# Scatter, tile loads and gathers of a routed feed-forward reordered, and one sum moved to GpSimd

### What is the reference?

```python
h = _layernorm(x, axis=-1) * (1 + ca) + sa
x = x + ga * _L0_attn_ref(h, L0_attn_inter_palace_weight)
h = _layernorm(x, axis=-1) * (1 + cb) + sb
...
shared = jax.nn.relu(xt @ sW1 + sb1) @ sW2 + sb2
top_p, top_i = jax.lax.top_k(probs, K)              # K = 3
cw = cw.at[jnp.arange(n)[:, None], top_i].set(top_p)
h = jax.nn.relu(jnp.einsum('nd,edh->neh', xt, eW1) + eb1)   # E = 15
ye = jnp.einsum('neh,ehd->ned', h, eW2) + eb2
routed = jnp.einsum('ned,ne->nd', ye, cw)
return (shared + routed).reshape(b, l, d)
```

### What was edited?

The ranking and the weight splits move to earlier units and the third stage's routing to later ones. SyncE waits for the scatter before it issues any tile weight. GpSimd's gathers wait until all eight chunks of gating rows are loaded; to allow that, every chunk has a buffer and a semaphore of its own, and the chunks of the last stage are issued right behind the last tile store. The gathers no longer add: each of the three results of a token has its own buffer, all twelve of stage 0 come first, and nothing waits between them. The sum of stage 0 (two additions, the gate, the residual) is made by GpSimd after the last gather is issued, that of stage 1 by VectorE in two parts, the first in the loop over the jobs at job 30; before, VectorE made the sum of stage 0 at job 22. The last stage's routing weights are turned at the end of the tile stage instead of at job 5.

```diff
--- before.py
+++ after.py
@@ -82,10 +82,10 @@
 BIAS_UNIT = 18
 SECOND_UNIT = 27
 GATEROW_UNIT = 74
-ROUTE = ((47, 50, 54, 59, 62), (91, 94, 98, 103, 106), (131, 134, 138, 143, 146))
-RANK_UNIT, BIASES_UNIT = 126, 142
-RANKING = (127, 128, 130, 132, 133, 135, 136, 140)
-SPLIT_W2, SPLIT_W1 = 111, 121
+ROUTE = ((47, 50, 54, 59, 62), (91, 94, 98, 103, 106), (143, 146, 150, 155, 158))
+RANK_UNIT, BIASES_UNIT = 110, 126
+RANKING = (111, 112, 113, 115, 116, 117, 119, 121)
+SPLIT_W2, SPLIT_W1 = 76, 82
 
 
 def side_units():
@@ -105,9 +105,9 @@
 SIDE = {}
 for _u, _use in side_units():
     SIDE.setdefault(_u, []).append(_use)
-TAIL_SIDE = {0: [("turn", PAIRS - 1, 0, 0)], 3: [("back", 0, 0, 0)], 5: [("back", 1, 0, 0), ("h2T", LAST, 0, 0)],
-             7: [("logit", LAST, 0, 0)]}
-JOB_SIDE = {5: [("cwT", LAST, 0, 0)], EXPERTS + LAG + 1: [("back", SORTED, 0, 0)]}
+TAIL_SIDE = {0: [("turn", PAIRS - 1, 0, 0)], 3: [("back", 0, 0, 0)], 4: [("h2T", LAST, 0, 0)], 5: [("back", 1, 0, 0)],
+             6: [("logit", LAST, 0, 0)], GROUPS + 1: [("cwT", LAST, 0, 0)]}
+JOB_SIDE = {EXPERTS + LAG + 1: [("back", SORTED, 0, 0)]}
 END_PARTS = (slice(0, QC // 2), slice(QC // 2, QC))
 USES = [use for u in sorted(SIDE) for use in SIDE[u]] + [
     use for sides in (TAIL_SIDE, JOB_SIDE) for g in sorted(sides) for use in sides[g]]
@@ -268,7 +268,9 @@
         xT = [prob[:, 6 + k] for k in range(2)]
         hid = [prob[:, 8 + k] for k in range(2)]
         yrow = [prob[:, k] for k in (10, 11, 4, 5)]
-        yacc = [QQ[k][:, 0:CH].bitcast(F32).rearrange("p (c d) -> p c d", d=D) for k in range(SORTED)]
+        vspace = val[:].rearrange("p b n c q e -> p (b n c q e)")
+        yacc = [[QQ[k][:, CH * j:CH * (j + 1)].bitcast(F32).rearrange("p (c d) -> p c d", d=D) for j in range(2)]
+                + [vspace[:, CH * k:CH * (k + 1)].rearrange("p (c d) -> p c d", d=D)] for k in range(SORTED)]
         gaterow = vtmp[:].rearrange("p k c f -> p (k c f)")[:, 0:D]
         spart = ghi[:, 0:2, 0:B * M]
         shift = h2f[:].rearrange("p c d -> p (c d)")[:, 0:B * H * C].rearrange("p (b h c) -> p b h c", b=B, c=C)
@@ -365,7 +367,7 @@
         lexp = sem("lexp")
         cw_ok = sem("cw_ok")
         cw_wr = [sem(f"cw_wr{p}") for p in range(DENSE)]
-        rows_ld = [sem(f"rows_ld{j}") for j in range(CHUNKS)]
+        rows_ld = [sem(f"rows_ld{j}") for j in range(DENSE * CHUNKS)]
         tri_ok = sem("tri_ok")
         zero_ok = sem("zero_ok")
         zero_wr = sem("zero_wr")
@@ -463,8 +465,17 @@
         def twice(tile):
             return as_f32(tile).unsqueeze(1).broadcast_to((128, 2, CH))
 
-        def row_buffer(k):
-            return as_words(KK[k % NG]).rearrange("p (k t) -> p k t", t=CH)
+        def row_buffers(k):
+
+            lo, hi = CHUNK * (k % CHUNKS), min(E, CHUNK * (k % CHUNKS + 1))
+            if k < CHUNKS:
+                return [(lo, hi, as_words(KK[k]).rearrange("p (k t) -> p k t", t=CH)[:, 0:hi - lo])]
+            if k < CHUNKS + 2:
+                return [(lo, hi, rows[:, k - CHUNKS])]
+            if k == CHUNKS + 2:
+                return [(lo + 2 * i, lo + 2 * i + 2, QQ[2 + i][:].bitcast(F32).rearrange("p (k t) -> p k t", t=CH))
+                        for i in range(2)]
+            return [(lo, hi, vspace[:, SORTED * CH:(SORTED + hi - lo) * CH].rearrange("p (k t) -> p k t", t=CH))]
 
         @block.sync
         def _(sp):
@@ -582,25 +593,26 @@
             def row_chunk(k):
 
                 p, j = k // CHUNKS, k % CHUNKS
-                lo, hi = CHUNK * j, min(E, CHUNK * (j + 1))
                 sp.wait_ge(cw_wr[p], 16)
                 if p == 0:
                     sp.wait_ge(td_mm, 2 * (j + 1))
                 else:
-                    sp.wait_ge(gat_ok, gated_jobs(min(E, CHUNK * (j + 1))))
-                sp.dma_start(row_buffer(k)[:, 0:hi - lo], cw_d[p:p + 1, lo:hi].broadcast_to((128, hi - lo, CH))
-                             ).then_inc(rows_ld[j], 16)
+                    sp.wait_ge(y_ok, GROUPS)
+                    sp.wait_ge(pv_done, CLASSES)
+                for lo, hi, buf in row_buffers(k):
+                    sp.dma_start(buf, cw_d[p:p + 1, lo:hi].broadcast_to((128, hi - lo, CH))).then_inc(rows_ld[k], 16)
 
             sp.wait_ge(et_ok, 1)
             sp.wait_ge(wcat_wr, 32)
+            sp.wait_ge(scat, 16 * TOKENS * K)
             for g in range(4):
                 tile_weights(g)
-            sp.wait_ge(scat, 16 * TOKENS * K)
             for g in range(XRING):
                 tile_rows(g)
-            for g in (4, 5, 8):
+            for g in (4, 5):
                 tile_weights(g)
             routing(0)
+            tile_weights(8)
             for g in (6, 7, 9):
                 tile_weights(g)
             for g in range(GROUPS):
@@ -616,10 +628,10 @@
             def store(p):
                 sp.dma_start(tokens(out, p), att[p][:]).then_inc(out_wr, 16)
 
+            sp.wait_ge(taken, USE["back", SORTED, 0, 0])
+            store(SORTED)
             sp.wait_ge(sum_ok[0], 1)
             store(0)
-            sp.wait_ge(taken, USE["back", SORTED, 0, 0])
-            store(SORTED)
             sp.wait_ge(sum_ok[1], 1)
             store(1)
             for k, c in enumerate(END_PARTS):
@@ -757,16 +769,21 @@
             root_guess(0, QC)
             for k in range(YRING):
                 pool.wait_ge(y_wr[k], 16 * len(range(k, GROUPS, YRING)))
-            for k in range(K):
-                for s in range(SORTED):
-                    if k:
-                        pool.wait_ge(gath[s], 16 * QC * k)
+            for k in range(DENSE * CHUNKS):
+                pool.wait_ge(rows_ld[k], 16 * len(row_buffers(k)))
+            pool.wait_ge(pv_done, CLASSES)
+            for s in range(SORTED):
+                for k in range(K):
                     for i in range(QC * s, QC * (s + 1)):
-                        if k:
-                            p.indirect_dma_start(yacc[s][:, i % QC], None, ys_d, line_of(i, k), compute_op=ALU.add
-                                                 ).then_inc(gath[s], 16)
-                        else:
-                            p.indirect_dma_start(yacc[s][:, i % QC], None, ys_d, line_of(i, k)).then_inc(gath[s], 16)
+                        p.indirect_dma_start(yacc[s][k][:, i % QC], None, ys_d, line_of(i, k)).then_inc(gath[s], 16)
+            part = xT[1].rearrange("p (c d) -> p c d", d=D)
+            pool.wait_ge(gath[0], 16 * QC * K)
+            pool.wait_ge(tu_mm, GROUPS)
+            pool.wait_ge(taken, USE["back", 0, 0, 0])
+            link(p.tensor_tensor(part, yacc[0][0], yacc[0][1], ALU.add))
+            link(p.tensor_tensor(part, part, yacc[0][2], ALU.add))
+            link(p.tensor_tensor(part, part, over_classes(gaterow, QC), ALU.mult))
+            p.tensor_tensor(att[0][:], att[0][:], part, ALU.add).then_inc(sum_ok[0], 1)
 
         @block.scalar
         def _(act):
@@ -903,11 +920,11 @@
                     shared_hidden(s // 2)
                 if s in (2, 4):
                     gated_sum(s // 2 - 1)
-                if s == 5:
+                if s == 4:
                     act.wait_ge(side_mm, USE["h2T", LAST, 0, 0])
                     nc.scalar.activation(h2T[:], spare[:], ACT.Identity, bias=modT[:, 0, 1:2], scale=cb1[:, 1:2]
                                          ).then_inc(taken, 1)
-                if s == 8:
+                if s == 7:
                     exp_logits(LAST)
                 if s >= 2:
                     tile_outputs(s - 2)
@@ -1358,8 +1375,10 @@
 
             def row_of(p, e):
                 k = CHUNKS * p + e // CHUNK
-                dve.wait_ge(rows_ld[k % CHUNKS], 16 * (p + 1))
-                return row_buffer(k)[:, e % CHUNK]
+                dve.wait_ge(rows_ld[k], 16 * len(row_buffers(k)))
+                for lo, hi, buf in row_buffers(k):
+                    if lo <= e < hi:
+                        return buf[:, e - lo]
 
             def gate_hidden(g):
 
@@ -1391,8 +1410,8 @@
                 last.then_inc(hid_ok, 1)
 
             evacuate(PAIRS - 1)
-            for s in range(GROUPS + 1):
-                if s:
+            for s in range(GROUPS + 2):
+                if 1 <= s <= GROUPS:
                     tile_hidden(s - 1)
                 for use in TAIL_SIDE.get(s, []):
                     if use[0] == "h2T":
@@ -1406,19 +1425,24 @@
                     link(inverse_root(0, QC, link))
                 if s == 3:
                     normal_rows(LAST)
+                if s == 7:
+                    probabilities(LAST)
                 if s == 8:
-                    probabilities(LAST)
+                    best_experts()
                 if s == 9:
-                    best_experts()
-            weights(LAST)
+                    weights(LAST)
+
+            part = xT[0].rearrange("p (c d) -> p c d", d=D)
+
+            def three_results(p):
+                dve.wait_ge(gath[p], 16 * QC * K)
```

(11 more changed lines are left out.)

### What did one profiled run look like?

One profiled execution on the slowest core, in us unless ns is written; L12 is line 12 of the kernel. 1 busy time (PEld: TensorE's weight loads), 2 busy tenths in 40 slices (PEclk: granted clock), 3 DMA queues, 4 the chain that ended last, 5 costly groups with the idle time before them and its releaser, 6 DMA issues. The chain is left out here.

```text
span 367.7 us, 6501 instructions
## 1 busy us (share of the span) xinstructions
PE 319.9 (87%) x2355; PEld 144.0 (39%) x2355; DVE 161.8 (44%) x504; ACT 286.4 (78%) x284; POOL 94.6 (26%) x105
## 2 busy tenths in 40 slices
PE   3889889998999999899999799899997899994392
PEld 1642223222332323232222233222576877762271
DVE  7894024235152400523802754100454589770672
ACT  2769999999999999999999899999556554440231
POOL 3892001601000000100000156661010005888800
PEclk9999999999999999999999999999999999999587
DMA  7698999341000599900000005425535985732401
GB/s 232 214 325 277 294 364 320 96 185 74 3 2 0 198 308 393 337 0 2 0 2 0 3 22 160 137 66 160 184 114 140 372 346 216 304 38 36 94 9 62
DMA packets 39556, 55.94 MB, mean 152 GB/s; under 512 B 3872, under 2 KB 22850, under 8 KB 38752
## 3 DMA queue, kind: packets, MB, share of 16 engines
q1 hardware_dynamic: 35756, 51.92, 42.0%
q0 software_dynamic: 3328, 3.16, 4.1%
q10 hardware_dynamic: 436, 0.39, 0.3%
HBM read 34.92 MB, written 22.51 MB: 156 GB/s over the span
## 5 line engine op out<-in xcount | busy, mean ns | idle before, releaser
L831 ACT ACTIVATE prob<-slot 128x1536 f32<-128x1536 f32 x171 | 233.8, 1494 | 7.7 <-PE slot L1536 7.1
L1631 PE MATMUL acc<-prob,val 128*18 128x512 f32 x1024 | 136.4, 605 | 2.9 <-DVE oT L1136 1.9
L1536 PE MATMUL slot<-QQ,KK 32*128 32x512 f32 (+1 forms) x768 | 92.9, 409 | 9.2 <-ACT prob L831 7.6
L1536 PEld LDWEIGHTS slot<-QQ,KK 32*128 32x128 f32 x768 | 43.9, 187 | 127.9 <-ACT prob L831 93.0
L677 POOL TENSOR_TENSOR rstd<-rstd,power 128x4 f32<-128x4 f32 (+1 forms) x6 | 7.4, 1239 | 184.8 <-DVE rstd L975 184.8
L860 ACT ACTIVATE ghi<-prob 128x512 fp32r<-128x512 f32 x26 | 16.3, 632 | 36.2 <-DVE prob L1372 36.2
L1136 DVE COPY oT<-acc 128x512 f32<-128x512 f32 x8 | 5.5, 692 | 63.4 <-PE acc L1631 63.4
L1631 PEld LDWEIGHTS acc<-prob,val 128*18 128x18 f32 x1024 | 17.4, 96 | 31.7 <-issue 29.4
L766 POOL DMA_INDIRECT QQ<-ys_d,line x16 | 26.7, 1670 | 4.9 <-issue 4.9
L1372 DVE SCALAR_TENSOR_TENSOR prob<-slot,bcol,KK 128x512 f32<-128x512 f32 x30 | 22.4, 749 | 8.0 <-PE slot L1711 7.6
L755 POOL DMA_INDIRECT xs_d<-xtok,line x24 | 23.3, 973 | 7.3 <-issue 6.4
(11 more groups left out here) (277 smaller groups left out, 342.1 us busy)
## 6 DMA issues: line engine op xcount, KB each, us to landing
KK<-cw_d SPq DMA_DIRECT2D x6, 1024.0 KB, 7.8
KK<-wcat SPq DMA_DIRECT2D x32, 128.0 KB, 2.1
KK<-kd SPq DMA_DIRECT2D x14, 256.0 KB, 6.0
QQ<-qd SPq DMA_DIRECT2D x14, 256.0 KB, 6.1
KK<-kw SPq DMA_DIRECT2D x14, 256.0 KB, 7.0
xs_d<-ffT SPq DMA_DIRECT2D x1, 2580.0 KB, 14.6
rows<-xs_d SPq DMA_DIRECT2D x10, 258.0 KB, 4.3
ys_d<-prob SPq DMA_DIRECT2D x10, 256.0 KB, 7.3
```

The costliest lines, as they stand in the source:

```text
L831: nc.scalar.activation(ring[:, at:at + n * CH], slot[u % 2][:, 0:n * CH], ACT.Exp, scale=SCALE).then_inc(exp_done, 1)
L1536: return mm(dst, KK[n][r, s, c * M:(c + 1) * M], QQ[n][r, lo:hi], start=True, stop=True, tile_position=(32 * q, 0))
L1631: last = mm(acc[32 * q:32 * q + 2 * HV], val[:, b, n // 2, c, q, HV * odd:HV * odd + 2 * HV], prob[:, (G * cl + q) % RING], start=c == 0 a ...
```

### What were the times without the change?

| | before |
|---|---|
| time, median of 3 | 368.19 us |
| time of the profiled execution | 369.24 us |
| span of its trace | 367.7 us |
| TensorE busy | 319.9 us (87%) |
| ScalarE busy | 286.4 us (78%) |
| VectorE busy | 161.8 us (44%) |
| GpSimd busy | 94.6 us (26%) |
| mean granted TensorE clock | 0.975 |

### What happened to the run time?

Run time went up by 2.9%.

The changed kernel took 378.22 us (median of 10 runs, 376.65 to 379.87); the kernel before took 367.64 us in 10 runs (365.92 to 372.51). The ratio is 1.029, 95% interval 1.0258 to 1.0323: slower by 10.6 us.

What follows compares the result with a forecast made beforehand. The late tile stage, gating rows and gathers were to set the end: gathers from 323 us, last landing 355.5, last matmuls 359.8, then 8 us of sums and stores. About 0.3 us above before gave 368.5 us, range 362.5 to 373.

Steps and rivals of the forecast that it cites:

- The scatter ends 7 us sooner: GpSimd's scatter, started behind the third root at 207.8 us through the earlier ranking, should end near 245 instead of 252 us.
- Sixteen tile weights behind it take 17.8 us, so the tile stage ends 10 us later and its last store goes out at 308 us: SyncE's 16 tile weights behind the scatter, 1.11 us each, move the last tile store from 298 to near 308 us.
- Then the gating rows land in 13 to 15 us and the gathers start near 323 us: Behind the last tile store, 3.75 MB of last-stage gating rows land; GpSimd's gathers start near 323 instead of 307 us.
- 24 gathers without addition in 30 us, the last landing 32.5 us behind the first start: GpSimd's 24 gathers at the scatter's pace, 0.95 + 0.30 us each, have their last landing near 355.5 us.
- Two additions of 0.7 us each: VectorE's two additions behind the last gather's landing take 1.4 us.
- One gating, one low part and the last matmuls in 2.9 us: Behind VectorE's two additions, these steps end near 359.8 us; before, the last such matmul was at 359.3 us.
- TensorE's own work would end near 355 us and doesn't set the end: TensorE's work, no longer stopped for 11 us but begun 10 us later, ends near 355 us, off the critical end.

### Why was the prediction wrong?

The main cause of the measured outcome: the change put two waits on the one chain that sets the end, and together they cost 24.9 us (378.22 us with them, 353.28 us with both undone), more than the 14 us that the rest of the change saves. SyncE's tile weights behind the scatter cost 15.9 us alone (362.33 us with them put back under the scatter), the gathers' wait for the gating rows 9.3 us alone (368.96 us with the gathers freed of it).

The forecast was 368.5 us, no change, with a range to 373; the kernel took 378.22. Point by point:

- *The scatter ends 7 us sooner.* Right: its last transfer landed 8.8 us sooner (242.81 us instead of 251.58), and SyncE went on behind it 7.9 us sooner (243.74 us instead of 251.59).
- *Sixteen tile weights behind it take 17.8 us, so the tile stage ends 10 us later and its last store goes out at 308 us.* Right: they took 17.27 us, and the store went out at 307.47 us. The forecast took this for a net loss of 10 us; undoing it gave 15.9, because it had also eaten the scatter's gain. With the tile weights back under the scatter the last store went out at 291.75 us, 6.3 us sooner than in the kernel before.
- *Then the gating rows land in 13 to 15 us and the gathers start near 323 us.* This is the step that failed. From the store's issue to the first gather it was 21.3 us, and the gathers started at 328.81 us. The rows' own transfers were sized well: 12.9 us from the first issue at 315.03 to the last landing at 327.9. What the sum left out is what lies before them: the last stage's routing weights are first written to DRAM. That small write took 6.88 us behind tile stores and 1.75 MB of the third stage's gating rows still in flight, where the same write before took 1.5 us, issued 7 us behind the last store into nearly empty queues. No run takes the write away, so it stays open how much of the 6.88 us is the write's own and how much the rows would have waited anyway for the transfers in flight: the DMA engines moved 310 to 358 GB/s until 312 us, and only from there to 315 us did they fall to 121 GB/s. Either way the sum had a term of nothing where 6.9 us passed. A transfer that others wait for has to stand in the sum with the latency that it has at its new place in the queue.
- *24 gathers without addition in 30 us, the last landing 32.5 us behind the first start.* Right: 32.7 us. Before, the adding ones took 1.67 us each plus 0.30 between them, against 1.03 plus 0.30 now. The stretch from the first gather to the landing that VectorE waits for fell from 36.6 us for the 20 gathers up to stage 0's last to 32.7 us for all 24. This gain does not depend on the queues being empty: with the gathers freed of their wait for the gating rows the first eight, beside those rows' transfers, kept a step of 1.34 us. What it is worth of the 14 us is not separated by a run.
- *Two additions of 0.7 us each.* Missed by 1.9 us: they took 1.65 us each, as GpSimd adds at the same moment. With GpSimd's sum left out they took 0.69 us.
- *One gating, one low part and the last matmuls in 2.9 us.* They took 3.8 us (364.85 to about 368.6), the matmuls at a granted clock of 0.50 after TensorE had idled for 12.9 us.
- *TensorE's own work would end near 355 us and doesn't set the end.* Right: it stopped at about 353.6 us with little left, and stood idle until 366.54.

The terms missed are 5.8, 1.9 and 0.9 us, 8.6 us in all. The forecast's sum ended at a span of about 367.8 us (359.8 + 8), and the span was 376.3, 8.5 us more. (The forecast put itself 0.3 us above before, while its own figures, 359.8 against 359.3, differ by 0.5; next to the miss this is nothing.) The remaining 1.2 us of the miss of 9.7 is no step of the kernel: the forecast set the span nearly equal to the time, while the profiled execution of 376.3 us of span took 377.88 us.

On the two additions the Trainium skill, page "SBUF — State Buffer", section "SBUF: two separate sides", says that VectorE and GpSimd share one pair of ports, which one instruction locks for its whole length, also a VectorE operation with two inputs in SBUF when it meets a GpSimd operation that reads SBUF. By that rule the two sums slow each other, and this trace agrees: beside GpSimd's sum VectorE's additions took 1.64 us instead of 0.69, while the gating operation at 364.85 us, one of whose two 128x512 inputs is in PSUM, kept its 0.75 us.

### What carries over to other kernels?

Keeping two kinds of transfers apart in time is a wait, and a wait on the chain that ends last costs up to its full length, until another path sets the end: here 17.3 us of tile weights cost 15.9 us, and a first gather 11.6 us later cost 9.3. Weigh it against what the contention costs on that chain (here 0.03 to 0.04 us a gather), not against the longer landing of each transfer. When a step is put behind another, list everything that must run between them, the small writes and the serial issue of many transfers too. When two engines sum operands in SBUF at the same moment, VectorE and GpSimd are a poor pair (here 1.64 us an addition instead of 0.69), unless the slowed one is off the chain.

### What did the runs show of the hardware?

- Indirect gathers and SyncE's transfers run beside each other nearly unharmed: with 356 GB/s on the DMA engines (320 to 330 us of the kernel whose gathers don't wait for the gating rows) GpSimd issued a gather every 1.34 us, against 1.31 us on average in the changed kernel, where 52 to 75 GB/s flowed. The landing grew from 2.5 to 6.3 us.
- A gather that adds into its destination holds GpSimd for 1.67 us, one that doesn't for 1.03 us (means of 16 transfers of the kernels before and after). The adding ones had only SyncE's last loads beside them; when these were over, most took 1.55 us.
- A 30 KB write took 6.9 us to land behind 256 KB tile stores and 1.75 MB of row loads in flight (310 to 358 GB/s), and 1.5 us with the DMA share at 0.18.
- GpSimd's four operations on 128x512 took 1.27, 1.26, 1.59 and 1.59 us, so its sum of a stage (5.9 us with the gaps) is some twice as long as VectorE's four operations at 0.69 us each.
